# Two cycles per loop pass on the four compute engines of a graph transformer layer

### What does this kernel compute?

```python
def _L0_gnn_ref(x, adj_mask, ln1_g, ln1_b, ln2_g, ln2_b, Wq, bq, Wk, bk, Wv, bv, Wo, bo, W1, b1, W2, b2):
    B, S, H = x.shape                                   # 64, 128, 256
    nx = _layernorm(x, ln1_g, ln1_b)
    q = (nx @ Wq + bq).reshape(B, S, HEADS, HEAD_DIM)
    k = (nx @ Wk + bk).reshape(B, S, HEADS, HEAD_DIM)
    v = (nx @ Wv + bv).reshape(B, S, HEADS, HEAD_DIM)
    scores = jnp.einsum('bqhd,bkhd->bhqk', q, k) / np.sqrt(HEAD_DIM)
    scores = jnp.where(adj_mask[:, None, :, :], scores, NEG)
    attn = jax.nn.softmax(scores, axis=-1)
    out = jnp.einsum('bhqk,bkhd->bqhd', attn, v).reshape(B, S, H)
    x = x + out @ Wo + bo
    nx = _layernorm(x, ln2_g, ln2_b)
    return x + jax.nn.gelu(nx @ W1 + b1, approximate=False) @ W2 + b2
```

### What does the change do?

The loops of TensorE, ScalarE, VectorE and GpSimd advance by two and hold `cycle(i)` and `cycle(i + 1)`. They run seven passes for the 14 cycles. The order of the instructions and the semaphore values that they wait for are the same. SyncE's loop is not touched.

```diff
-            with pe.Fori(1, NG - 1) as i:
+            with pe.Fori(1, NG - 1, 2) as i:
                 cycle(i)
+                cycle(i + 1)
             last_cycle()
...
-            with act.Fori(1, NG - 1) as i:
+            with act.Fori(1, NG - 1, 2) as i:
                 cycle(i)
+                cycle(i + 1)
             last_cycle()
...
-            with dve.Fori(1, NG - 1) as i:
+            with dve.Fori(1, NG - 1, 2) as i:
                 cycle(i)
+                cycle(i + 1)
             last_cycle()
...
-            with pool.Fori(1, NG - 1) as i:
+            with pool.Fori(1, NG - 1, 2) as i:
                 cycle(i)
+                cycle(i + 1)
             last_cycle()
```

### What did one profiled run look like?

How to read it: one execution, slowest core, us unless ns; L and a number is a source line. 1 busy time by engine, 2 the same in 40 slices (tenths; PEclk the granted TensorE clock), 3 DMA queues, 4 the chain that set the end, 5 groups by cost and what they waited for, 6 DMA issues and landing times.

```text
span 741.6 us, 19698 instructions
## 1 busy us (share of the span) xinstructions
PE 688.4 (93%) x5820; PEld 598.2 (81%) x5820; DVE 469.3 (63%) x2147; ACT 518.0 (70%) x1591; POOL 451.5 (61%) x509
## 2 busy tenths in 40 slices
PE   3647499999999999999999999999999999999988
PEld 3545478889797988889797988889797888889787
DVE  5563855848486776848576675848576675848230
ACT  3452676959678696958678696968778686968632
POOL 2440574575848566575857566575847667585743
PEclk9958889999999999999999999999999999999999
DMA  8017252553626263553626263453616264443500
GB/s 266 12 50 221 55 171 81 160 156 103 198 71 213 57 207 96 156 159 93 204 63 211 62 208 103 155 159 92 205 51 209 73 191 124 147 130 99 164 29 29
DMA packets 86546, 96.99 MB, mean 131 GB/s; under 512 B 18432, under 2 KB 78080, under 8 KB 86528
## 3 DMA queue, kind: packets, MB, share of 16 engines
q1 hardware_dynamic: 83440, 96.63, 43.6%
q10 hardware_dynamic: 3088, 0.14, 0.3%
HBM read 54.80 MB, written 41.94 MB: 130 GB/s over the span
## 4 chain that ended last, share of the span: by engine, by line
PE 53%; DVE 12%; issue 11%; POOL 9%; ACT 9%; DMA 3%; SPq 1%; ACTq 1%; DVEq 0%; POOLq 0%
PE ps L295 43%; ACT prob L568 7%; POOL prob L990 5%; PE ps L366 4%; DVE prob L746 3%; POOL x_res L985 3%; PE ps L302 2%; DMA blocks_dram<-prob_blocks 2%; POOL x_hat L970 2%; DVE st L693 1%; ACT x2T_hi L550 1%; DVE x L778 1%; DMA g2c<-in_L_gnn_ln_g 1%; DVE prob_blocks L763 1%; SPq L217 1%
## 5 line engine op out<-in xcount | busy, mean ns | idle before, releaser
L568 ACT ACTIVATE prob<-prob,row_min 128x128 f32<-128x128 f32 x512 | 198.5, 391 | 44.4 <-DVE row_min L746 44.4
L990 POOL TENSOR_TENSOR prob<-prob,inv_sum 128x512 f32<-128x512 f32 x128 | 132.9, 1049 | 119.6 <-DVE inv_sum L754 119.4
L1001 POOL TENSOR_TENSOR h_lo<-prob,h_hi 128x512 fp32r<-128x512 f32 x128 | 160.9, 1293 | 3.3 <-ACT h_hi L586 2.6
L399 PE MATMUL ps<-w_hi,h_hi 128*128 128x256 f32 x512 | 147.1, 287 | 0.0
L401 PE MATMUL ps<-w_hi,h_lo 128*128 128x256 f32 x512 | 144.3, 282 | 0.0
L400 PE MATMUL ps<-w_lo,h_hi 128*128 128x256 f32 x512 | 144.0, 281 | 0.0
L746 DVE CUSTOM_DVE_ANT_0 prob<-ps,mask 128x128 f32<-128x128 f32 x512 | 112.7, 283 | 9.3 <-DVE rstd L722 7.5
L295 PE MATMUL ps<-x2T_hi,w_hi 128*128 128x512 f32 x256 | 108.2, 423 | 8.8 <-ACT x2T_hi L550 7.4
L295 PE MATMUL ps<-x2T_hi,w_lo 128*128 128x512 f32 x256 | 101.6, 397 | 0.0
L778 DVE TENSOR_TENSOR x<-ps,x_res 128x256 f32<-128x256 f32 x64 | 27.2, 424 | 116.1 <-PE ps L295 91.2
L581 ACT ACTIVATE prob<-ps,ff_bias 128x512 f32<-128x512 f32 x128 | 87.6, 684 | 18.3 <-PE ps L295 17.1
(11 more groups left out here) (86 smaller groups left out, 1433.2 us busy)
## 6 DMA issues: line engine op xcount, KB each, us to landing
blocks_dram<-prob_blocks SPq DMA_DIRECT2D x256, 128.0 KB, 3.1
pT<-blocks_dram SPq DMA_DIRECT2D x64, 512.0 KB, 3.9
x_in<-in_x SPq DMA_DIRECT2D x16, 512.0 KB, 5.0
x_res<-in_x SPq DMA_DIRECT2D x32, 256.0 KB, 3.7
out<-y_out SPq DMA_DIRECT2D x64, 128.0 KB, 3.6
pT<-in_L_gnn_W SPq DMA_DIRECT2D x2, 1024.0 KB, 9.8
adj_in<-in_adj SPq DMA_DIRECT2D x16, 64.0 KB, 2.0
stage_a<-in_L_gnn_Wq SPq DMA_DIRECT2D x1, 256.0 KB, 5.5
```

The costliest lines, as they stand in the source:

```text
L399: pe.matmul(ps[:, bank, 0:H], h_hi[:, f, rows], w2_hi[:, f, :], start=(f == 0), stop=False)
L568: last = act.activation(prob[:, j, h, :], prob[:, j, h, :], ACT.Exp, bias=row_min[:, j, h:h + 1], scale=-1.0, accum_out=row_sum[:, j, h:h ...
L990: nc.gpsimd.tensor_tensor(prob[:, j, hs, :], prob[:, j, hs, :], inv_sum[:, j, hs].unsqueeze(2).broadcast_to([P, R, S]), ALU.mult).then_inc ...
L1001: nc.gpsimd.tensor_tensor(h_lo[:, f, :], h_f32[:, f, :], h_hi[:, f, :], ALU.subtract).then_inc(h_lo_ok, 1)
```

### What were the times without the change?

| | |
|---|---|
| median of three runs | 746.36 us (744.79 to 747.48) |
| the profiled execution's own time | 743.46 us |
| its span in the profile | 741.6 us |
| mean granted TensorE clock | 0.972 |
| busy: TensorE matmul, weight load | 688.4 us (93%), 598.2 us (81%) |
| busy: VectorE, ScalarE, GpSimd | 469.3 us, 518.0 us, 451.5 us |

### What was predicted before the run?

The prediction took the loop to be bound by TensorE, whose matmuls are busy 41.55 us of a 41.90 us pass. Cheaper returns gave 746.4 - 0.4 = 746.0 us, in a range from 743.5 to 761.0.

### Did it help?

Slower: a run takes 0.78% more time than it did.

| | before | after |
|---|---|---|
| median | 745.15 us (743.27 to 747.48, 8 runs) | 751.14 us (748.85 to 752.03, 8 runs) |
| profiled execution | 743.46 us, span 741.6 us | 751.22 us, span 749.4 us |
| mean granted TensorE clock | 0.972 | 0.966 |

The kernel became slower: the ratio is 1.0078, 95% interval 1.0059 to 1.0097, which is 4.4 to 7.2 us. The two spans differ by 7.8 us; about 2.1 us of that is there before the loop is in its second cycle (137.2 us before, 139.3 us after), where the granted clock of the two executions differs.

A forecast was written before the change was run, and what follows sets the result against it.

The forecast's parts named there:

- The returns are free now, so fewer of them bring nothing: At the engines' loop heads: returns cost almost nothing now, so taking away seven gives back under 0.5 us.
- The sum is no change, 746.0 us: Whole kernel: 746.4 - 0.4 = 746.0 us, with a chance of 0.50 for the same time.
- If it ends slower, it is code loading: At TensorE's loop head: doubled body fetched at seven returns, adding 12 us to give 758 us; chance of slower 0.38.
- 0.31 us of slack: TensorE's idle time before its first weight load, ended by ScalarE's copy into x2T_hi; subtracted from each 2.0 us fetch wait.
- a small DMA of 2.0 us: The small adjacency load, whose 2.0 us wait was taken as the price of TensorE's instruction fetch at each return.

### Why was the prediction wrong?

**The main cause.** The kernel is 6.0 us slower (751.14 against 745.15 us), chiefly because VectorE, at each of its six returns, stands idle for about 2.0 us until its first instructions have been loaded again; 0.82 us of each wait reaches the end, 4.9 us in all. With VectorE's loop alone put back to one cycle the kernel took 744.8 us; with VectorE's loop alone doubled it took 750.9 us. That the wait is one for loading shows in when it ends: the first instruction behind a return came 1.76 to 2.00 us after VectorE's instruction packet started to move, at all 18 returns of a long VectorE body (six with all four loops doubled, six with VectorE's alone, one with seven cycles per pass, five with the return moved), although the packet started anywhere from 0.12 us before to 2.6 us after VectorE fell idle.

**"The returns are free now, so fewer of them bring nothing": held.** No engine had idle time of its own at a loop head before the change. With the loops of TensorE, ScalarE and GpSimd alone doubled, the ratio was 0.9987 (0.9964 to 1.0011).

**"The sum is no change, 746.0 us": the step that failed.** It put the loading of instructions at nothing, and so left out that a return which is free with a body of 214 instructions need not be free with one of 406. The nine packets of VectorE's instruction queue in 14 passes showed that the short body stays on the chip; they said nothing about a body twice as long. After the change that queue moved 44 packets, five from each return to the next, and the returns cost 4.9 us in place of nothing. The Trainium skill's page "Runtime: NRT & Kernel Launch" (Instruction fetch mechanics) says that a taken branch out of the held window stalls until its target has been fetched; the trace agrees, with 1.88 to 2.06 us at each of the six returns.

**"If it ends slower, it is code loading": right in kind, wrong in engine, count and size.** The prediction priced this for TensorE, because its body is the longest: seven returns, 2.0 us each less 0.31 us of slack, 12 us. With the loops doubled, the queue taken to be TensorE's moved three packets more in the whole run, all in the loop's first pass, so TensorE's body of 670 instructions (722 weight loads and 722 matmuls in the trace) was loaded once. Its first weight load after a return waits for ScalarE's copy as before (0.28 to 0.32 us). The engine with the longest body was not the one that had to load again. The Trainium skill's page "Runtime: NRT & Kernel Launch" (Instruction fetch mechanics) gives 2,048 held instructions for TensorE and 512 for most engines. VectorE's 406 instructions are fewer than 512 and were fetched again all the same, so that count alone would not have given the outcome here, and the measurement decides. The 406 are no undercount: where VectorE ran straight on, its queue moved three packets of 8,192 bytes for the 384 instructions of two cycles, by estimate 64 bytes each. Which length tips it was not tried. The prediction's number of returns was off by one as well: seven passes make six returns, since the last pass falls through.

**The slack was mis-sized.** The prediction took the wait from a small DMA of 2.0 us, and 1.88 to 2.06 us came out. No run shows that the two have the same cause: the packet itself took 0.40 to 0.65 us, and what fills the rest of the time to the first instruction the trace does not name. The prediction subtracted 0.31 us of slack, TensorE's idle time at its own loop head. What came off the wait was more: VectorE's idle time took up 0.2 us, and about 1.1 us went into the time that `oT_lo` had lain ready before TensorE's output projection read it, so that 0.82 us of each wait reached the end. That the place of the return sets its price was shown by moving VectorE's return to a point where it waits 2.7 us for TensorE in any case: the same doubled loops took 746.3 us, ratio 1.0016 (0.9995 to 1.0036), though that return waited longer, with 3.0 to 4.7 us of idle time.

**A longer body is not slow in itself.** With seven cycles in VectorE's pass, 1,366 instructions, and one return, the kernel took 747.2 us, ratio 1.0011 (0.9985 to 1.0037): one cycle of 43.13 us, the others from the second on 41.84 to 41.93 us, as in the kernel before. The Trainium skill's page "Runtime: NRT & Kernel Launch" (Instruction fetch mechanics) says of long kernels that the sequencer streams them without holding them whole; these cycles agree.

**What stays open.** 4.9 us are placed cycle by cycle and the medians differ by 6.0 us; the interval of 4.4 to 7.2 us holds both, and the remaining 1.1 us was not placed. The granted clock differs from one execution to the next, and the time with it: beside the experiments the kernel before had a median of 743.0 us in the nine executions at 0.972 and 746.4 us in the eight at 0.966. The five executions of the kernel after at 0.966 had 751.1 us, which is 4.7 us more; its only one at 0.973 took 748.85 us, 5.8 us more. The moved return waits longer because its packet starts later, 1.0 to 2.6 us after VectorE falls idle. In these stretches the DMA engines were 0.87 to 0.95 busy; that their traffic holds the packet back was not tested.

### What carries over to other kernels?

Before a loop body is lengthened, look at what the return costs now (idle time in front of the first instruction of each engine) and whether the instruction queues move anything inside the loop. Here both were nothing, so there was nothing to win, and a body that was no longer held turned each of VectorE's returns into a wait of some 2 us. Count the body of each engine by itself, since the engine with the most instructions here was not the one that had to load again. Where a long body is wanted, return rarely, or at a point where that engine has to wait anyhow.

### What did the runs show of the hardware?

- A return with a body that is not held cost VectorE 1.88 to 2.15 us of idle time at twelve returns with two cycles per pass, and 2.37 us at the one return with seven. The instruction packet itself took 0.40 to 0.65 us.
- The first instruction followed 1.76 to 2.00 us after the start of that packet at all of these, and at five returns where the DMA engines were 0.87 to 0.95 busy. There the packet started 1.0 to 2.6 us late, and the idle time was 3.0 to 4.7 us.
- VectorE fetches 1,366 instructions in a row beside its work with no cycle longer than 41.93 us but the one with the return, so sequential loading was hidden here.
- A VectorE body of 214 instructions was held over 14 passes, and one of 406 was fetched again in each pass.
- The instruction queues move different sizes: 8,192 bytes in each packet for VectorE, and 16,384 bytes in each of the queue taken to be TensorE's. The Trainium skill's page "Runtime: NRT & Kernel Launch" (Instruction fetch mechanics) has refills of 16 KiB for every engine; for VectorE the measurement differs, and decides.
